# Indirect DMAs of a routed transformer block: a fixed pause before each pair, or a wait for the pair before, with a new instruction order

## The chip, the cores and the metric

The kernel runs on one core of a Trainium2 chip. The metric is the device time of one execution in microseconds (us); lower is better. The engines are named as in the profile: PE (TensorE), ACT (ScalarE), DVE (VectorE), POOL (GpSimd), SP (SyncE).

## The reference, cut to what matters

```python
x = x + 0.5 * ffn(layernorm(x))        # stage A
x = x + attention(layernorm(x))        # stage B
x = x + 0.5 * ffn(layernorm(x))        # stage C, same weights as A

def ffn(x):                            # 8 experts, each token uses its best 2
    probs = softmax(x @ gate_w.T + gate_b)
    topk_vals, topk_idx = top_k(probs, 2)
    expert_out = relu(x @ w1[e] + b1[e]) @ w2[e] + b2[e]      # for each expert e
    return sum over the two chosen of expert_out[topk_idx] * topk_vals
```

x is 16 batches x 512 tokens x 128 values in float32. Attention has 8 heads of 32, with low-rank keys and values. An expert is 128 to 256 to 128.

## The kernel before

**Stages and chunks.** A batch of 512 tokens passes through A, B and C. In A and C the batches are grouped into chunks: `A_CHUNKS = (1, 1, 2, 3, 3, 3, 3)` and `C_CHUNKS = (3, 3, 3, 3, 2, 1, 1)`. Chunks are numbered through, A has 0 to 6 and C has 7 to 13. So chunk 1 is batch 1 of A, chunk 2 is batches 2 and 3, chunk 3 is batches 4 to 6; chunk 11 is batches 12 and 13 of C, chunk 12 is batch 14. The first chunk of A and the last of C (batch 15) are dense: all experts run on all tokens. The others are routed.

**A routed chunk.** DVE and PE choose the experts and work out where each token goes (`pos`). POOL scatters the normalised tokens into rows of a DRAM buffer sorted by expert (`scat`, L1080, 4 steps a batch, each of two indirect DMAs of 128 rows x 512 bytes). SP loads the rows back in quads of up to four tiles of 128 rows (`xload`, L977) with the weights of each tile's expert (`wload`, L992). PE and ACT compute them (`xg`, `h`, `y`), DVE adds the bias, SP stores results (`ystore`, L1001). POOL gathers each token's two results into `Y` (`gat`, L1100, again 4 steps a batch of two indirect DMAs), DVE adds them to x (`comb`, L1487, 8 operations), and in C SP stores the batch (L1008). 15 batches are routed in either stage, so there are 120 `scat` steps and 120 `gat` steps.

**Attention** (stage B) of a batch needs its combine of A: `norm` (L1335), `scaled` (L1354), the transposes, q, k, v, row maxima (L1522), exponentials, products, `wo` (L1507).

**Waits around POOL.** The scatters of a chunk wait for its positions and for the loads of the chunk before, which share the DRAM buffer. Its first load waits for all its scatters. The gathers wait for all result stores of the chunk, and for a free one of two `Y` buffers, which the combine two batches back frees. A combine waits for the 4 gathers of its batch.

**Order.** Each engine's order of steps is made before the launch by a planner (`plan`). It walks a modelled time: every step has costs for its engines (`PARTS`), predecessors and a due time, and an engine that is free takes the ready step that is due first. The due times are not times of the chip, only ranks. For attention of batch b they are offsets from `FIRST_B + PERIOD * b + B_SHIFT[b]`. For a routed chunk of m batches from batch `first` (shift is its entry of `A_SHIFT` or `C_SHIFT`):

```python
if s == "A":
    experts = FIRST_B + PERIOD * first - A_LEAD - quads * A_PACE + shift
    pace, route, gather = A_PACE, experts - A_ROUTE, FIRST_B + PERIOD * first - A_LEAD + shift
else:
    norms = [FIRST_B + PERIOD * (first + j) + C_NORM + shift for j in range(m)]
    route = norms[-1] + C_ROUTE
    experts = route + C_FIRST
    pace = C_PACE
    gather = experts + quads * pace + C_GATHER
```

Quad q is due at `experts + q * pace`, scatter k at `route + 6 + 3 * k`, gather k from `gather + 3 * k`. The planner also keeps the starts of two `scat` or `gat` steps at least `GAP` apart.

**The pause.** Ahead of each `scat` and each `gat` step POOL runs `apart()`: a memset of a tile of 128 x 900 float32 that nothing reads (L1064), and a wait for its own end. It stands ahead of the step's other waits.

Of the kernel before, what the change touches and what calls it, by code (L numbers as in the profile page):

```python
# [12 lines left out]
P = 128  # L13
# [3 lines left out]
TILES, HEADS, GROUP = 4, 8, 4  # L17
# [10 lines left out]
FIRST = tuple(sum(CHUNKS[CHUNKS_OF[s][0]:c]) for s in "AC" for c in CHUNKS_OF[s])  # L28
# [4 lines left out]
W_QUADS, XS_RING, XG_RING, HG_RING, YS_RING, Y_RING, XN_RING, XF_RING, C_RING = 2, 3, 2, 4, 2, 2, 4, 1, 3  # L33
# [48 lines left out]
def split_name(b, g):  # L82
# [4 lines left out]

PERIOD, FIRST_B = 55.8, 402.13  # L90
WANTED = {"norm": -181.77, "scaled": 208.65, "xT": 64.31, ("q", 0): -348.82, ("k", 0): 20.78, ("v", 0): 70.72,
          ("v", 1): 12.14, ("q", 1): -293.5, ("k", 1): -221.42, "wo": -12.59}
GROUP_GAP, MAX_PACE, S_FIRST, S_PACE, PV, ADD, SUM = 9.85, 8.63, -152.21, 10.35, -18.04, 25.75, 122.2
A_LEAD, A_PACE, A_ROUTE, A_NORMS = 33.05, 13.07, 110.52, 4.09
C_NORM, C_ROUTE, C_FIRST, C_PACE, C_GATHER = 99.77, 26.94, 48.92, 41.1, 178.45
LOAD_AHEAD, W_AHEAD = -174.41, -91.25
B_SHIFT = [-45.94, 156.45, -395.38, -2.6, 18.62, -76.01, -24.33, -12.08, -137.74, 76.52, 14.37, -16.89, -92.14, 19.46, 125.88, 151.65]
A_SHIFT = [-140.94, -141.09, -27.92, -103, -50.64, 151.19, 77.3]
C_SHIFT = [10.97, 57.59, 46.79, 109.37, 76.9, -392.14, 364.71]
GAP = 3.6  # L100


def wanted_attention(b):
# [21 lines left out]
def wanted_experts(s, c):  # L125
# [59 lines left out]
    "load": ((("SP", 0.48),), 4.0), "logits": ((("PE", 0.9), ("DVE", 0.15)), 0.0),  # L185
    "top1": ((("DVE", 2.2), ("ACT", 0.25)), 0.0), "top2": ((("DVE", 2.0), ("ACT", 0.2)), 0.0),
    "rank1": ((("PE", 0.3), ("DVE", 0.25)), 0.0), "gate": ((("DVE", 0.9),), 0.0),
    "rank2": ((("PE", 1.0), ("DVE", 4.6)), 0.0), "scat": ((("POOL", 3.4),), 3.0),
# [3 lines left out]
    "gat": ((("POOL", 3.4),), 3.0), "comb": ((("DVE", 2.6),), 0.0), "store": ((("SP", 0.48),), 2.5),  # L192
    "weights": ((("SP", 6.5),), 3.0), "b2": ((("PE", 1.9), ("ACT", 0.48)), 0.0), "cen": ((("PE", 2.0), ("DVE", 0.75)), 0.0),
    "wqo": ((("PE", 1.0), ("ACT", 0.9), ("DVE", 0.6)), 0.0), "kv": ((("PE", 1.0), ("ACT", 0.48)), 0.0),
    "wkv": ((("PE", 0.9), ("ACT", 0.48), ("DVE", 0.6)), 0.0),
# [503 lines left out]
def macaron_kernel(nc, x, wq, wkv_down, wk_up, wv_up, wo, gate_w, gate_b, w1, b1, w2, b2, out):  # L699
# [17 lines left out]
    order = all_steps()  # L717
# [15 lines left out]
    comb_turn = {batch: i for i, batch in enumerate(combs)}  # L733
# [7 lines left out]
    with ExitStack() as ctx:  # L741
        def sb(name, shape, dt=F32):
            return ctx.enter_context(nc.sbuf_tensor(name, shape, dt))

        def sem(name):
            return ctx.enter_context(nc.semaphore(name))
# [5 lines left out]
        gw_T, gate_bias = sb("gw_T", [P, EXPERTS]), sb("gate_bias", [P, EXPERTS])  # L752
        first_wins = sb("first_wins", [P, EXPERTS])
        ident = sb("ident", [P, P])
        pause = sb("pause", [P, 900])
        ones = sb("ones", [P, P])
        minus_one = sb("minus_one", [1, P])
        earlier = sb("earlier", [P, P])
# [70 lines left out]
        gy_in = [sem(f"gy_in{i}") for i in range(Y_RING)]  # L829
        scat_in = {s: [sem(f"scat_in{s}{i}") for i in range(XN_RING)] for s in "AC"}  # L830
# [56 lines left out]
        def scattered(s, b):  # L887
            return 32 * TILES * len([old for old in range(b % XN_RING, b + 1, XN_RING) if CHUNK_OF[s][old] != DENSE[s]])
# [11 lines left out]
        def ring_count(i, ring, each=16):  # L900
            return each * (i // ring + 1)
# [113 lines left out]
        @block.gpsimd  # L1015
        def _(pool):
            n_links = 0

            def linked(ins):
                nonlocal n_links  # L1020
                n_links += 1
                ins.then_inc(pool_link, 1)
                pool.wait_ge(pool_link, n_links)

            pool.memset(minus_one[:], -1.0)
            linked(pool.memset(ident[:], 0.0))
            pool.affine_select(out=ident[:], in_=ident[:], compare_op=ALU.not_equal, fill=1.0, base=0,
                               pattern=[[-1, P]], channel_multiplier=1)
            pool.memset(ones[:], 1.0).then_inc(ident_made, 1)
            pool.memset(zeros, 0.0).then_inc(zeros_made, 1)  # L1030
            pool.memset(up_to[:], float(P))
            for e in range(EXPERTS):
                pool.memset(first_wins[:, e:e + 1], float(EXPERTS - e))
            pool.iota(slot_ints, pattern=[[P, NT_MAX]], base=0, channel_multiplier=0)
            linked(pool.memset(same_expert[:], 0.0))
            pool.tensor_copy(slot_starts[:], slot_ints)
            pool.affine_select(out=earlier[:], in_=ones[:], compare_op=ALU.is_gt, fill=0.0, base=0,
                               pattern=[[1, P]], channel_multiplier=-1)
            pool.affine_select(out=up_to[:], in_=up_to[:], compare_op=ALU.is_ge, fill=0.0, base=0,
                               pattern=[[1, EXPERTS], [-1, EXPERTS]], channel_multiplier=0)  # L1040
            for t in range(T_MAX):
                linked(pool.affine_select(out=same_expert[:], in_=same_expert[:], compare_op=ALU.not_equal, fill=1.0,
                                          base=-t * EXPERTS, pattern=[[-1, EXPERTS]], channel_multiplier=1))
            pool.tensor_copy(spread[:, 0:EXPERTS], same_expert[:])
            for t in range(T_MAX):
                last = pool.affine_select(out=spread[:, (t + 1) * EXPERTS:(t + 2) * EXPERTS], in_=same_expert[:],
                                          compare_op=ALU.is_gt, fill=0.0, base=t * EXPERTS, pattern=[[0, EXPERTS]],
                                          channel_multiplier=-1)
            last.then_inc(consts_made, 1)

            def add(at):

                m, j = divmod(at.k, GROUP)
                kt = m % TILES
                pool.wait_ge(a_done, at.count("a_done", "s", m))
                if j == 0:
                    index, g = previous_added(at.index, m // TILES)
                    wait(pool, d_full, at.count("d_full", "sum", g, index))
                pool.tensor_tensor(pairs[:, kt // 2, j, :], probs[:, kt - 1, j, :], probs[:, kt, j, :],
                                   ALU.add).then_inc(S["p_added"], 1)  # L1060

            def apart():

                linked(pool.memset(pause[:], 0.0))  # L1064

            def scat(at):

                s, c, t = at.stage, at.index, at.k
                apart()
                if t == 0:  # L1070
                    pool.wait_ge(S["pos_done"], at.count("pos_done", "rank2", 0))
                    if c == routed_chunks(s)[0]:
                        pool.wait_ge(zero_in[s], 16)
                    else:
                        for q in range(max(0, n_quads(c - 1) - XS_RING), n_quads(c - 1)):
                            i = quad_turn[s, c - 1, q]
                            pool.wait_ge(xs_in[i % XS_RING], ring_count(i, XS_RING))
                b = FIRST[c] + t // TILES
                for k in range(2):
                    pool.indirect_dma_start(out=slots[s][:], out_offset=bass.IndirectOffsetOnAxis(ap=pos[s, c % C_RING][:, k, t:t + 1], axis=0),  # L1080
                                            in_=xn[s][:, xn_place(s, b) + t % TILES, :], in_offset=None).then_inc(
                        scat_in[s][b % XN_RING], 16)

            def gat(at):

                s, b, n = at.stage, at.index, at.k
                c = CHUNK_OF[s][b]
                i = comb_turn[s, b]
                apart()
                if n == 0:  # L1090
                    if b == FIRST[c]:
                        for q in range(max(0, n_quads(c) - YS_RING), n_quads(c)):
                            j = quad_turn[s, c, q]
                            pool.wait_ge(y_out[j % YS_RING], ring_count(j, YS_RING))
                    if i >= Y_RING:
                        s0, b0 = combs[i - Y_RING]
                        pool.wait_ge(S["comb_done"], counts["comb_done", (s0, b0, "comb", 0)])
                t = (b - FIRST[c]) * TILES + n
                for k in range(2):
                    pool.indirect_dma_start(out=Y[:, i % Y_RING, k, n, :], out_offset=None, in_=results[s, c][:],  # L1100
                                            in_offset=bass.IndirectOffsetOnAxis(ap=pos[s, c % C_RING][:, k, t:t + 1], axis=0)).then_inc(
                        gy_in[i % Y_RING], 16)

            walk("POOL", {"add": add, "scat": scat, "gat": gat})


# [756 lines left out]
```

## Time and profile before

| | |
|---|---|
| Time, median of 3 runs | 1222.92 us (1222.8 to 1225.29) |
| Time of the profiled execution | 1225.29 us |
| Its span, first to last instruction | 1223.5 us |
| Busy: PE, ACT, DVE, POOL | 1150.6, 958.0, 724.7, 678.9 us |
| Mean granted PE clock | 0.946 of full speed |
| DMA, mean over the span | 165 GB/s |

Busy times are sums over one profiled execution and overlap. A busy PE may still wait inside a matmul or run at a lower clock. POOL's busy time has the pauses and the issuing of indirect DMAs, not the transfers themselves, which go on after it. The chain that ended last is the sequence of work, followed back from the last instruction, in which each piece released the next.

### The profile page before, as it was taken

To read this page: it belongs to the slowest core of one execution; us is meant where nothing else is said; L and a number is where in the kernel's file an instruction comes from. 1 tells how busy PE (TensorE), PEld (TensorE's weight loads), DVE (VectorE), ACT (ScalarE), POOL (GpSimd) and SP (SyncE) were. 2 spreads that over 40 slices of the span, in tenths; PEclk is the share of its full clock that TensorE was granted. 3 is DMA by queue.
4 is the path that set the end of the run, shared out by engine and by line. 5 is a ranking of instruction groups with operands and counts; after the bars stand their busy time and mean duration, and the time that the engine had idled before them with its cause. 6 is when DMAs were issued, how large, how long until landed. Compare 5 with 4: busy or idle time off the path is not lost.

```text
span 1223.5 us, 25810 instructions
## 1 busy us (share of the span) xinstructions
PE 1150.6 (94%) x8142; PEld 762.4 (62%) x8142; DVE 724.7 (59%) x2254; ACT 958.0 (78%) x2383; POOL 678.9 (55%) x768
## 2 busy tenths in 40 slices
PE   7989898999989989999999999999999999999896
PEld 3666576666666545676666665665766446667575
DVE  4775438666496745665555867555756636647245
ACT  4457748789898898997888888898989888888532
POOL 2035548537370887803876777881820884257646
PEclk8977888799999979999999998999999989999988
DMA  8056546456574115655677645567652144676872
GB/s 279 10 206 192 162 144 193 126 156 202 158 214 147 55 39 177 208 172 157 200 215 228 194 139 164 186 201 206 183 157 60 41 151 125 182 214 176 250 253 80
DMA packets 159882, 202.05 MB, mean 165 GB/s; under 512 B 16938, under 2 KB 103426, under 8 KB 159747
## 3 DMA queue, kind: packets, MB, share of 16 engines
q1 hardware_dynamic: 144196, 168.90, 44.8%
q0 software_dynamic: 15360, 31.49, 8.9%
q8 instruction: 67, 1.10, 0.4%
q14 instruction: 67, 0.55, 0.2%
q10 hardware_dynamic: 192, 0.02, 0.0%
HBM read 152.50 MB, written 47.84 MB: 164 GB/s over the span
## 4 chain that ended last, share of the span: by engine, by line
PE 68%; ACT 20%; DVE 4%; issue 3%; POOL 3%; DMA 2%; SPq 0%; POOLq 0%; ACTq 0%; DVEq 0%
PE psum L1568 63%; ACT probs L1173 7%; ACT psum L1182 6%; PE psum L1686 2%; DVE neg_m L1522 2%; POOL Y L1100 2%; ACT xnC L1138 1%; DMA wt<-packed 1%; ACT xnA L1138 1%; PE psum L1653 1%; ACT hg L1219 1%; POOL pause L1064 1%; ACT xnB L1138 1%; PE psum L1751 1%; ACT xg_T L1247 1%
## 5 line engine op out<-in xcount | busy, mean ns | idle before, releaser
L1522 DVE TENSOR_REDUCE neg_m<-psum 128x1 f32<-128x512 f32 x512 | 317.5, 685 | 189.4 <-PE psum L1568 188.9
L1568 PE MATMUL psum<-nat 32*128 32x512 f32 x2048 | 372.7, 667 | 2.8 <-ACT nat L1251 1.5
L1182 ACT ACTIVATE psum<-psum,neg_m 128x512 f32<-128x512 f32 x512 | 340.9, 681 | 34.5 <-DVE neg_m L1522 33.7
L1173 ACT ACTIVATE probs<-psum 128x512 f32<-128x512 f32 x512 | 266.0, 627 | 37.7 <-PE psum L1568 36.4
L1080 POOL DMA_INDIRECT slots_A<-xnA,posA x120 | 117.1, 976 | 197.9 <-DMA xs<-slots_A 64.3
L1100 POOL DMA_INDIRECT Y<-results_C,posC x120 | 115.4, 962 | 170.8 <-DMA results_C<-ys 130.9
L1064 POOL MEMSET pause<- 128x900 f32 x240 | 207.6, 865 | 0.1
L1568 PEld LDWEIGHTS psum<-xg_T,wt 128*128 128x128 f32 x1296 | 163.6, 200 | 49.7 <-ACT psum L1182 14.7
L1568 PEld LDWEIGHTS psum<-nat 32*128 32x128 f32 x2048 | 135.7, 191 | 91.7 <-issue 22.1
L1568 PE MATMUL psum<-xg_T,wt 128*128 128x128 f32 x1296 | 180.2, 290 | 7.4 <-DMA wt<-packed 3.3
L1568 PEld LDWEIGHTS psum<-wt,hg 128*128 128x128 f32 x1296 | 153.0, 193 | 27.6 <-ACT hg L1219 9.6
L1100 POOL DMA_INDIRECT Y<-results_A,posA x120 | 115.4, 962 | 93.1 <-DMA results_A<-ys 58.2
L1568 PE MATMUL psum<-wt,hg 128*128 128x128 f32 x1296 | 162.9, 279 | 3.5 <-ACT hg L1219 3.0
L1080 POOL DMA_INDIRECT slots_C<-xnC,posC x120 | 116.8, 973 | 71.7 <-DVE posC L1471 35.9
L1568 PE MATMUL psum<-m_rows,heads_one 32*128 32x512 f32 x512 | 131.2, 793 | 0.0
L1568 PE MATMUL psum<-probs,V 128*32 128x512 f32 x1024 | 119.6, 608 | 7.7 <-ACT probs L1173 7.7
L1219 ACT ACTIVATE hg<-psum 128x512 f32<-128x512 f32 (+1 forms) x168 | 97.0, 614 | 29.2 <-PE psum L1568 29.2
L1182 ACT ACTIVATION_READ_ACCUMULATOR psum<-psum,neg_m 128x1 f32 x512 | 116.4, 227 | 0.0
L1502 DVE TENSOR_TENSOR ys<-psum,wt 128x512 f32<-128x512 f32 x84 | 56.9, 677 | 87.8 <-PE psum L1568 87.8
L1568 PEld LDWEIGHTS psum<-probs,V 128*32 128x32 f32 x1024 | 33.1, 112 | 75.7 <-issue 58.3
L1568 PEld LDWEIGHTS psum<-m_rows,heads_one 32*128 32x128 f32 x512 | 37.5, 194 | 28.7 <-issue 27.5
L1247 ACT ACTIVATE xg_T<-psum 128x512 f32<-128x512 f32 x84 | 49.6, 613 | 6.5 <-PE psum L1686 6.3
(190 smaller groups left out, 1374.9 us busy)
## 6 DMA issues: line engine op xcount, KB each, us to landing
wt<-packed SPq DMA_DIRECT2D x324, 320.0 KB, 4.0
xs<-slots_A SPq DMA_DIRECT2D x36, 256.0 KB, 4.3
results_A<-ys SPq DMA_DIRECT2D x36, 256.0 KB
xs<-slots_C SPq DMA_DIRECT2D x36, 256.0 KB, 4.4
results_C<-ys SPq DMA_DIRECT2D x36, 256.0 KB
X<-in_L_attn_x_dram SPq DMA_DIRECT2D x16, 256.0 KB, 8.0
out_dram<-X SPq DMA_DIRECT2D x16, 256.0 KB, 3.9
packed<-probs SPq DMA_DIRECT2D x1, 2560.0 KB, 9.0
```

What stands on the lines that cost most here:

```text
L1064: linked(pool.memset(pause[:], 0.0))
L1080: pool.indirect_dma_start(out=slots[s][:], out_offset=bass.IndirectOffsetOnAxis(ap=pos[s, c % C_RING][:, k, t:t + 1], axis=0), in_=xn[s][: ...
L1100: pool.indirect_dma_start(out=Y[:, i % Y_RING, k, n, :], out_offset=None, in_=results[s, c][:], in_offset=bass.IndirectOffsetOnAxis(ap=pos ...
L1138: last = act.activation(xn[s][:, xn_place(s, b) + n, :], X[:, b % X_RING, n, :], ACT.Identity, bias=shift[s][:, n:n + 1], scale=rstd[s][:, ...
L1173: act.activation(probs[:, kt, j, :], at.banks()[j][:], ACT.Exp).then_inc(a_done, 1)
L1182: act.activation(at.banks()[j][:], at.banks()[j][:], ACT.Exp, bias=neg_m[:, g, n, j:j + 1], accum_out=sums[:, g, n, j:j + 1]).then_inc(S[" ...
L1219: act.activation(hg[:, i % HG_RING, 0:n, :, :].rearrange("p n u t -> p (n u t)"), bank[:, 0:n * UNITS * P], ACT.Relu).then_inc(a_done, 1)
L1247: act.activation(xg_T[:, i % XG_RING, 0:columns], a_bank(at)[:, 0:columns], ACT.Copy).then_inc(a_done, 1)
L1502: V_.tensor_tensor(ys[:, i % YS_RING, 0:len(tiles), :], bank[:, 0:len(tiles) * P].rearrange("p (i d) -> p i d", d=D), wt[:, first:first + ...
L1522: V_.tensor_reduce(neg_m[:, g, n, j:j + 1], at.banks()[j][:], AX.X, ALU.max, negate=True).then_inc(S["r_done"], 1)
L1568: return nc.tensor.matmul(dst, w, m, start=start, stop=stop)
L1686: last = nc.tensor.transpose(bank[:, tokens(n)], xs[:, i % XS_RING, n, :], ident[:])
```

## The change

`apart` takes the step and no longer runs the memset. In its place it waits for the two DMAs of the `scat` or `gat` step just ahead of this one in POOL's order to have landed. The tile `pause` goes. In the planner's costs a `scat` and a `gat` step take 2.5 of POOL instead of 3.4, `GAP` is 4.4 instead of 3.6, and all constants of the due times are different, so every engine's order of steps can differ.

```diff
-PERIOD, FIRST_B = 55.8, 402.13
+PERIOD, FIRST_B = 63.13, 306.72
-A_LEAD, A_PACE, A_ROUTE, A_NORMS = 33.05, 13.07, 110.52, 4.09
-C_NORM, C_ROUTE, C_FIRST, C_PACE, C_GATHER = 99.77, 26.94, 48.92, 41.1, 178.45
-LOAD_AHEAD, W_AHEAD = -174.41, -91.25
-B_SHIFT = [-45.94, 156.45, -395.38, -2.6, 18.62, -76.01, -24.33, -12.08, -137.74, 76.52, 14.37, -16.89, -92.14, 19.46, 125.88, 151.65]
-A_SHIFT = [-140.94, -141.09, -27.92, -103, -50.64, 151.19, 77.3]
-C_SHIFT = [10.97, 57.59, 46.79, 109.37, 76.9, -392.14, 364.71]
-GAP = 3.6
+A_LEAD, A_PACE, A_ROUTE, A_NORMS = 38.99, 16.09, 61.66, 6.02
+C_NORM, C_ROUTE, C_FIRST, C_PACE, C_GATHER = 103.6, 24.95, 22.51, 33.14, 325.7
+LOAD_AHEAD, W_AHEAD = -162.41, -47.49
+B_SHIFT = [-25.02, 86.3, -212.16, 16.52, 16.06, -100.68, 2.27, 18.71, -75.38, 28.32, 28.45, -57.8, 15.98, 3.91, 135.57, 122.22]
+A_SHIFT = [-208.77, -69.78, -15.45, -55.73, -16.27, 76.96, 38.74]
+C_SHIFT = [5.66, 55.45, 11.03, 72.97, -46.53, -297.85, 109.48]
+GAP = 4.4
...
-    "rank2": ((("PE", 1.0), ("DVE", 4.6)), 0.0), "scat": ((("POOL", 3.4),), 3.0),
+    "rank2": ((("PE", 1.0), ("DVE", 4.6)), 0.0), "scat": ((("POOL", 2.5),), 3.0),
...
-        pause = sb("pause", [P, 900])
...
-            def apart():
-                linked(pool.memset(pause[:], 0.0))
+            before = {step: old for old, step in zip(order["POOL"], order["POOL"][1:])}
+
+            def apart(at):
+                old = before.get(at.step)
+                if old and old[2] == "scat":
+                    s, c, t = old[0], old[1], old[3]
+                    b = FIRST[c] + t // TILES
+                    pool.wait_ge(scat_in[s][b % XN_RING], scattered(s, b) - 32 * (TILES - 1 - t % TILES))
+                if old and old[2] == "gat":
+                    i = comb_turn[old[:2]]
+                    pool.wait_ge(gy_in[i % Y_RING], ring_count(i, Y_RING, 32 * TILES) - 32 * (TILES - 1 - old[3]))
...
-                apart()
+                apart(at)
```

The offsets of the attention's steps (`WANTED` and the line with `GROUP_GAP`) and the costs of `gat` change in the same way.

## Rows read from the trace of the kernel before

**Rows 1.** The page, busy us (share of the span) and instructions.
```profile
PE 1150.6 (94%) x8142; PEld 762.4 (62%) x8142; DVE 724.7 (59%) x2254; ACT 958.0 (78%) x2383; POOL 678.9 (55%) x768
```

**Rows 2.** The page, the chain that ended last, shares by engine.
```profile
PE 68%; ACT 20%; DVE 4%; issue 3%; POOL 3%; DMA 2%; SPq 0%; POOLq 0%; ACTq 0%; DVEq 0%
```

**Rows 3.** Groups of POOL: busy us, mean ns | idle before it.
```profile
L1064 POOL MEMSET pause<- 128x900 f32 x240 | 207.6, 865 | 0.1
...
L1100 POOL DMA_INDIRECT Y<-results_C,posC x120 | 115.4, 962 | 170.8 <-DMA results_C<-ys 130.9 <-issue 18.3 <-POOL pause L1064 14.1
```

**Rows 4.** Windows: us, then busy us (instructions) by engine.
```profile
core 0: us, PE busy (x) PEld busy (x) DVE busy (x) ACT busy (x) POOL busy (x), PEclk, DMA share, GB/s
61.00:245.00 184.00, 166.28 (x1036) 117.62 (x1034) 109.54 (x397) 125.52 (x320) 100.97 (x108) 0.83 0.55 171
...
569.00:831.00 262.00, 257.07 (x1957) 171.10 (x1949) 162.98 (x455) 226.80 (x564) 201.76 (x216) 0.98 0.63 190
1150.00:1170.00 20.00, 14.00 (x101) 10.63 (x100) 4.25 (x20) 5.79 (x13) 5.39 (x6) 0.82 0.93 312
...
1200.00:1224.00 24.00, 13.34 (x86) 10.28 (x84) 13.43 (x41) 3.58 (x6) 12.40 (x14) 0.86 0.19 61
```

**Rows 5.** The chain that ended last, from 1100 us: start us, us, what.
```profile
1169.62 5.27 DMA results_C<-ys
...
1175.72 0.96 POOL Y L1100
```

**Rows 6.** POOL in order of time, the end: start us, us, instruction [idle before].
```profile
1209.45 0.96 POOL L1100 DMA_INDIRECT Y<-results_C,posC  x1 [0.27 <-POOL pause L1064]
...
1211.67 0.86 POOL L1064 MEMSET pause<- 128x900 f32 x1
1212.80 0.96 POOL L1100 DMA_INDIRECT Y<-results_C,posC  x1 [0.27 <-POOL pause L1064]
1214.06 0.95 POOL L1100 DMA_INDIRECT Y<-results_C,posC  x1 [0.30 <-issue]
```

**Rows 7.** DVE in order of time, combines and the last attention's output.
```profile
247.65 2.31 DVE L1487 SCALAR_TENSOR_TENSOR X<-Y,gateA,X 128x128 f32<-128x128 f32 x8
...
483.20 2.30 DVE L1487 SCALAR_TENSOR_TENSOR X<-Y,gateA,X 128x128 f32<-128x128 f32 x8
...
873.64 2.31 DVE L1487 SCALAR_TENSOR_TENSOR X<-Y,gateA,X 128x128 f32<-128x128 f32 x8
...
1157.02 0.69 DVE L1507 TENSOR_TENSOR X<-psum,X 128x512 f32<-128x512 f32 x1 [6.02 <-PE psum L1568]
...
1216.71 2.31 DVE L1487 SCALAR_TENSOR_TENSOR X<-Y,gateC,X 128x128 f32<-128x128 f32 x8 [1.47 <-DMA Y<-results_C,posC]
```

**Rows 8.** POOL in order of time, single indirect DMAs from 165 to 1087 us.
```profile
165.23 1.01 POOL L1080 DMA_INDIRECT slots_A<-xnA,posA  x1 [18.03 <-DMA xs<-slots_A]
...
230.69 0.95 POOL L1100 DMA_INDIRECT Y<-results_A,posA  x1 [0.30 <-issue]
...
486.25 0.96 POOL L1100 DMA_INDIRECT Y<-results_A,posA  x1 [1.66 <-DVE X L1487]
...
854.82 0.96 POOL L1100 DMA_INDIRECT Y<-results_A,posA  x1 [23.84 <-DMA results_A<-ys]
...
1086.95 0.97 POOL L1080 DMA_INDIRECT slots_C<-xnC,posC  x1 [0.30 <-issue]
```

**Rows 9.** SP in order of time, the first load of chunk 11.
```profile
1089.28 0.38 SPq L977 DMA_DIRECT2D xs<-slots_C  x1
```

**Rows 10.** DVE in order of time, one gate operation near the end.
```profile
1177.29 1.53 DVE L1425 TENSOR_SCALAR gateC<-rs 128x4 f32<-128x4 f32 x1
```

**Rows 11.** POOL in order of time, beside it.
```profile
1177.93 0.86 POOL L1064 MEMSET pause<- 128x900 f32 x1
```

**Rows 12.** DVE groups (busy us, mean ns) and one line's durations (min/median/max ns).
```profile
L1335 DVE TENSOR_SCALAR vepsC<-mvC 128x4 f32<-128x4 f32 x16 | 7.1, 445 | 0.6
...
L1335 DVE TENSOR_SCALAR vepsA<-mvA x16: 169/170/1583, 4.9 to 650.3; 128x4 f32<-128x4 f32 x16
```

More of the change, by code:

```diff
@@ L83, in split_name @@
     return "rsplit" if by_rows(b, g) else "msplit"
-PERIOD, FIRST_B = 55.8, 402.13
-WANTED = {"norm": -181.77, "scaled": 208.65, "xT": 64.31, ("q", 0): -348.82, ("k", 0): 20.78, ("v", 0): 70.72,
-          ("v", 1): 12.14, ("q", 1): -293.5, ("k", 1): -221.42, "wo": -12.59}
-GROUP_GAP, MAX_PACE, S_FIRST, S_PACE, PV, ADD, SUM = 9.85, 8.63, -152.21, 10.35, -18.04, 25.75, 122.2
-A_LEAD, A_PACE, A_ROUTE, A_NORMS = 33.05, 13.07, 110.52, 4.09
-C_NORM, C_ROUTE, C_FIRST, C_PACE, C_GATHER = 99.77, 26.94, 48.92, 41.1, 178.45
-LOAD_AHEAD, W_AHEAD = -174.41, -91.25
-B_SHIFT = [-45.94, 156.45, -395.38, -2.6, 18.62, -76.01, -24.33, -12.08, -137.74, 76.52, 14.37, -16.89, -92.14, 19.46, 125.88, 151.65]
-A_SHIFT = [-140.94, -141.09, -27.92, -103, -50.64, 151.19, 77.3]
-C_SHIFT = [10.97, 57.59, 46.79, 109.37, 76.9, -392.14, 364.71]
-GAP = 3.6
+PERIOD, FIRST_B = 63.13, 306.72
+WANTED = {"norm": -127.24, "scaled": 40.38, "xT": 39.47, ("q", 0): -250.29, ("k", 0): 5.18, ("v", 0): 54.98,
+          ("v", 1): -13.77, ("q", 1): -143.65, ("k", 1): -160.17, "wo": 17.86}
+GROUP_GAP, MAX_PACE, S_FIRST, S_PACE, PV, ADD, SUM = 10.95, 8.34, -55.65, 6.64, -21.51, 20.92, 60.72
+A_LEAD, A_PACE, A_ROUTE, A_NORMS = 38.99, 16.09, 61.66, 6.02
[5 more added lines that the diff above has]
+GAP = 4.4
 def wanted_attention(b):
@@ L191 @@
     "y": ((("PE", 1.75), ("DVE", 0.65)), 0.0), "ystore": ((("SP", 0.48),), 4.2),
-    "gat": ((("POOL", 3.4),), 3.0), "comb": ((("DVE", 2.6),), 0.0), "store": ((("SP", 0.48),), 2.5),
+    "gat": ((("POOL", 2.5),), 3.0), "comb": ((("DVE", 2.6),), 0.0), "store": ((("SP", 0.48),), 2.5),
     "weights": ((("SP", 6.5),), 3.0), "b2": ((("PE", 1.9), ("ACT", 0.48)), 0.0), "cen": ((("PE", 2.0), ("DVE", 0.75)), 0.0),
@@ L1088, in gat @@
                 i = comb_turn[s, b]
-                apart()
+                apart(at)
                 if n == 0:
```

## The prediction, made before the changed kernel ran

> **What bounds the kernel now.** I read the page first: its busy table, then the shares of the chain that ended last. The reader is to see that TensorE (PE) is busy 94% of the span and holds 68% of the chain, and that POOL, which issues every scatter and gather, has 3% of it [rows 1, 2]. So the kernel is bound by PE where nothing starves it. The profile's sum: span 1223.5 us, time of that execution 1225.29 us, so 1.8 us lie around the span; the median of the three runs, 1222.92 us, is 2.4 us below it. My sum is made against 1225.29 and then lowered by 2.4.
>
> POOL's groups come next [rows 3]. A step (`scat` or `gat`) is one pause of 865 ns and two indirect DMAs of about 0.96 us. The stretches by window [rows 4] show how full POOL's queue is: 72 steps (216 instructions, three a step) in the 262 us from 569 to 831, and 36 in the 184 us from 61 to 245, where PE is granted only 0.83 of its clock. Last I read the end of the chain [rows 5]: from 1169.62 us on it is not PE. Results of the last chunk but one land, then POOL issues 12 gathers without a break, the last lands, and VectorE (DVE) combines and the store goes out. PE is busy 14.0 of the 20 us from 1150 and 13.3 of the last 24 [rows 4].
>
> **The price of a step.** Start to start, a step takes 1212.80 - 1209.45 = 3.35 us, and the next step's first DMA begins 1.14 us after the last one's end: 0.87 for the pause and 0.27 for its link [rows 6]. The change takes both away and waits for the landing.
> - Gather: the last one's second DMA starts at 1214.06 and the combine that waits for it at 1216.71, 2.65 us later [rows 6, 7]. The landing is thus about 1.7 us after the DMA's end at 1215.01.
> - Scatter: the last second DMA of a chunk starts at 1086.95 [rows 8], and SyncE, which waits for it, starts the load at 1089.28 [rows 9]: 1.36 us after its end at 1087.92.
> - Reaction of POOL to a semaphore of another engine: a combine ends at 483.20 + 2.30 = 485.50 [rows 7], the gather behind it starts at 486.25 [rows 8], 0.75 us. The bound below is the 0.27 after the pause; the bound above is the 0.83 between the landing at 1174.89 (1169.62 + 5.27) and 1175.72 [rows 5]. I take 0.75, because the new wait is of that kind.
>
> So the gap grows from 1.14 to 1.7 + 0.75 = 2.4 us for a gather (+1.25; 0.8 with the low reaction, 1.35 with the high) and to 1.36 + 0.75 = 2.1 for a scatter (+1.0; 0.5 to 1.05). POOL's 240 steps take 120 x 4.6 + 120 x 4.35 = 1074 us in place of 806. Less work on POOL, more time in its queue.
>
> The rows make the gather land later than the scatter. The Trainium skill ("DMA: Bandwidth & Descriptors", Anatomy of one DMA) says that a DMA from this queue costs about 2.0 us plus its bytes over 436 GB/s, and that the receipt is slowest when HBM is written. For 64 KB that is an estimated 2.15 us from issue, for which the rows have 2.65 and about 2.3; by the page the gather's step would grow by about 0.75 instead of 1.25, and the sum below by some 5 us less in its last stage.
>
> **The end.** The 12 gathers have 11 gaps: 11 x 1.25 = 13.9 us (8.8 with the low reaction), all on the chain. Against it stands the new order. Due times: the experts of chunk 11 (batches 12 and 13, six quads) were due from 402.13 + 13 x 55.8 + 99.77 + 76.9 + 26.94 + 48.92 = 1380, 41.1 apart, to 1586, and are due from 306.72 + 13 x 63.13 + 103.6 - 46.53 + 24.95 + 22.51 = 1232, 33.14 apart, to 1398. The last attention was due at 402.13 + 15 x 55.8 + 151.65 = 1391 and is due at 306.72 + 15 x 63.13 + 122.22 = 1376. So chunk 11's quads, which ran beside or behind the last attention, go ahead of it, and their gathers can start earlier than 1175.72. But PE must do the same work: what comes out of the tail delays the attention that the tail also waits for. Its idle time there is 6.0 + 10.7 = 16.7 us, so the new order can give at most that. I take a gain of 6 and get +8 (from -8 to +14).
>
> **The start.** In the same order: scatters of chunk 1 (3 gaps) and chunk 2 (7 gaps) are in series, since chunk 2 waits for chunk 1's loads and chunk 3 for chunk 2's, +10; then POOL issues 12 scatters and 8 gathers without a break from 165.23 [rows 8], 12 x 1.0 + 8 x 1.25 = +22. The last gather of batch 3, issued at 230.69, lands 2.65 later at 233.3 and is combined at 247.65 [rows 7, 8]: 14 us of cover. So 32 - 14 = 18 us late at worst. Attention of batch 3 is queued behind it, and PE's idle time in 61 to 245 is already 184 - 166 = 18 us. The due times keep the order here (by the same formulas the scatters of chunk 3 are due from 280 both times, the gathers of batches 2 and 3 from 453, now 379). PE has quads of chunks 2 and 3 to fill part of the gap: I take +6, bounds 0 and 18.
>
> **The middle.** From 569 to 831 POOL waits only 262 - 72 x 3.36 = 20 us. With 36 of each kind the 72 steps cost 36 x 2.25 = 81 more, so the queue would be 61 us behind at 831. The wait of 23.84 before 854.82 [rows 8] absorbs 24, the four gathers there add 5: batch 13's attention would get its input 42 us late, of which 5 are covered (landing at 868.8, combine at 873.64 [rows 7]). So 37 us at worst. PE has other quads to work on, and the plan is made with a spacing of 4.4 in place of 3.6, so its order expects slow steps. Averaged, POOL's 1074 us are 88% of the span, where 806 were 66%. I take +5, bounds 0 and 37.
>
> **DVE.** While POOL works, small DVE operations stall: the TENSOR_SCALAR at 1177.29 took 1.53 us and ended at 1178.82, as the pause did (1177.93 + 0.86 = 1178.79) [rows 10, 11]. Its like, vepsC, averages 445 ns where vepsA's median is 170 [rows 12]. There are 96 of this kind (L1335 and L1354, three stages of 16 batches): at most 96 x 0.275 = 26 us of stall. The pause has 208 of POOL's 679 busy us [rows 1, 3], a third, so some 9 us go with it, and DVE holds 4% of the chain [rows 2]: I take -1, bounds 0 and -9. This agrees with the Trainium skill ("SBUF — State Buffer", Who interferes with whom): DVE's two-port modes (tensor_scalar, copy, cast) and GpSimd lock each other out for the whole instruction. It is the rule that speaks for the change: without the pauses that lock is gone for 208 us.
>
> SyncE, ScalarE and PE issue the same instructions. The freed tile (3.6 KB a partition) costs nothing. The waits add no instruction that computes.
>
> **Sum:** 1225.3 + 8 + 6 + 5 - 1 = 1243.3, less 2.4: 1241 us.
>
> **Rivals.**
> 1. The new order pays more than the waits cost (faster). Mechanism: chunk 11's quads ahead of the last attention. It decides from the point where the last 12 gathers start more than 14 us before 1175.72, and the start and the middle lie within their cover. The tail alone gives up to -8, DVE -1 to -3: 1225.3 - 10 - 2.4 = 1213. For it: PE's 16.7 idle us at the end and a clock of 0.82 and 0.86 there [rows 4], the stalls of rows 10. Against it: PE's work is the same, and POOL's is tightly packed.
> 2. POOL's queue becomes the bound in the middle (slower still). The middle term is then half to all of 37 instead of 5: 1254 to 1273, in the middle 1263. For it: 72 steps in 262 us, which at 4.5 us want 324. Against it: POOL waits long elsewhere (1223.5 us less 806 leaves 417), and the order was remade.
> 3. Nothing to be measured: the 12 gathers start 14 us earlier and take 14 us more, the rest is covered: 1223. The change surely does what it says, since a gather lands 1.7 us after its DMA's end and the pause is only 0.87 long; with landings below 1.1 us there would be nothing to see.
>
> **How the numbers follow.** My forecast (1228 to 1255) has 0.48, rival 1 has 0.23, rival 2 has 0.17, rival 3 has 0.12. No change from a fast run, within 0.2%, is 1220.5 to 1225.4, about what a measurement of this kernel can tell. Faster takes rival 1: 0.23. Same takes two thirds of rival 3, 0.08; the rest of it ends just above. Slower: 0.48 + 0.17 + 0.04 = 0.69. For eight in ten the range goes down to rival 1's 1213 and up to 1265, which leaves the far half of each rival out. The likeliest one's own range is 1228 to 1255.
>
> **What will show it.** Price of a step: starts of first DMAs 4.6 apart for gathers and 4.35 for scatters, in a burst; under 4.0 would make POOL's reaction the error. End: the time from the first of the last unbroken gathers to the last landing; 12 of them take 54 us, not 41. Start: batch 3's combine later than 247.65. Middle: POOL's waits between 569 and 831 gone, and PE's busy share there below 98%. DVE: vepsC near 300 ns. The prediction is wrong if the gathers for the last three batches are no longer in one burst and the last attention's output is added no later than at 1157.02 [rows 7], or if PE's clock from 61 to 245 rises well above 0.83.

## The result, and the profile after

The changed kernel takes 1302.43 us (median of 4 runs, 1295.76 to 1309.6), the kernel before 1222.86 us beside it (1215.18 to 1225.29). The ratio is 1.066, 95% interval 1.058 to 1.075: 6.6% slower. The direction was forecast; the 1241 us and the range up to 1265 were not. The profiled run of the kernel before, 1225.29 us, is its slowest, some 8 us above the medians of 1217 to 1218 that stand beside the experiments, so a delay read against its trace is up to that much too small.

The page of the changed kernel, busy us and then the shares of the chain that ended last, by engine and by line (span 1298.5 us):
```profile
PE 1177.9 (91%) x8142; PEld 777.1 (60%) x8142; DVE 698.0 (54%) x2254; ACT 959.0 (74%) x2383; POOL 469.2 (36%) x528
...
DMA 41%; PE 18%; POOL 15%; issue 14%; ACT 5%; DVE 5%; SPq 1%; POOLq 0%; DVEq 0%; ACTq 0%
PE psum L1577 17%; DMA Y<-results_A,posA 13%; DMA slots_C<-xnC,posC 10%; DMA slots_A<-xnA,posA 9%; POOL Y L1109 8%; DMA Y<-results_C,posC 7%; POOL slots_C L1089 4%; POOL slots_A L1089 3%; ACT probs L1182 2%; DVE neg_m L1531 2%; ACT psum L1191 2%; DMA results_C<-ys 1%; DVE X L1496 1%; SPq L991 1%; DMA wt<-packed 1%
```
Read it against [rows 1, 2]. POOL is busy 210 us less (the pauses), and its queue now holds most of the chain: 13 + 10 + 9 + 7 = 39% are landings of scatters and gathers and 15% POOL, where PE had 68% and POOL 3%.

What POOL waited for, in the changed kernel (us in total, times, longest):
```profile
POOL Y L1109 <- DMA Y<-results_A,posA: 166.7, 56, 5.5
POOL Y L1109 <- DMA Y<-results_C,posC: 141.0, 51, 5.9
POOL slots_A L1089 <- DMA slots_A<-xnA,posA: 125.0, 53, 4.8
POOL slots_C L1089 <- DMA slots_C<-xnC,posC: 116.1, 54, 4.2
```
A gather's landing costs more than a scatter's, and some cost far more than the average. POOL in order of time, loaded and in the quiet last stretch, against [rows 6], and then the windows from the pair's second DMA to the next step for one loaded and one quiet gap, columns as in [rows 4]:
```profile
888.49 0.95 POOL L1109 DMA_INDIRECT Y<-results_A,posA  x1 [4.08 <-DMA Y<-results_A,posA]
889.75 0.95 POOL L1109 DMA_INDIRECT Y<-results_A,posA  x1 [0.30 <-issue]
896.20 0.95 POOL L1109 DMA_INDIRECT Y<-results_A,posA  x1 [5.50 <-DMA Y<-results_A,posA]
...
1279.44 0.95 POOL L1109 DMA_INDIRECT Y<-results_C,posC  x1 [1.90 <-DMA Y<-results_C,posC]
1280.70 0.95 POOL L1109 DMA_INDIRECT Y<-results_C,posC  x1 [0.30 <-issue]
1283.48 0.95 POOL L1109 DMA_INDIRECT Y<-results_C,posC  x1 [1.83 <-DMA Y<-results_C,posC]
```
```profile
889.75:896.20 6.45, 6.45 (x50) 2.38 (x49) 2.48 (x4) 5.74 (x14) 0.95 (x2) 1.00 0.76 231
1280.70:1283.48 2.78, 0.00 (x0) 0.00 (x0) 2.00 (x7) 0.00 (x0) 0.95 (x2) 1.00 0.19 47
```
The gap ahead of a step, which was 1.14 us in every unbroken run, is 1.83 to 1.90 behind a gather in the quiet last stretch (a step of 1283.48 - 1279.44 = 4.04) and up to 5.88 elsewhere. In all, 232 gaps (first DMA's start less the last one's end) ended with a landing. The 126 behind a scatter have a median of 1.61 and a mean of 2.27 us, the 106 behind a gather 2.67 and 2.88.

The long gaps lie where the DMA engines are busy. From the start of the pair's second DMA to the next step's start, their mean share was under 0.3 for 37 gathers, whose gaps average 1.96 us, and above 0.8 for 42 gathers, whose gaps average 3.80. For scatters the same two groups average 1.74 (69 of them) and 3.45 (30). This is a reading of one trace; no run changed the load alone.

The windows of the changed kernel, columns as in [rows 4]:
```profile
61.00:245.00 184.00, 165.43 (x1066) 114.00 (x1066) 99.66 (x375) 130.18 (x325) 63.84 (x66) 0.86 0.52 162
569.00:831.00 262.00, 243.53 (x1790) 158.19 (x1792) 147.56 (x444) 212.43 (x529) 102.12 (x106) 0.95 0.56 168
```
Against [rows 4]: from 569 to 831 PE is busy 93% instead of 98%, and POOL issued 53 steps where it had issued 72. DVE's last attention output and one line's durations (min/median/max ns), against [rows 7] and [rows 12]:
```profile
1220.85 0.69 DVE L1516 TENSOR_TENSOR X<-psum,X 128x512 f32<-128x512 f32 x1 [9.92 <-PE psum L1577]
...
L1344 DVE TENSOR_SCALAR vepsC<-mvC x16: 169/170/190, 154.9 to 1222.9; 128x4 f32<-128x4 f32 x16
```
The last attention is 64 us later than at 1157.02, so most of the 75 us of span are lost before the tail.

### The profile page after: what moved, and what is told of

It reads as the page before. It is cut to its first block, busy times and chain, and to the rows that moved or that the text cites. A ratio compares the mean times of both kernels' runs of the same rounds, so it can differ in the third digit from the quotient of the medians.

```text
span 1298.5 us, 25565 instructions
## 1 busy us (share of the span) xinstructions
PE 1177.9 (91%) x8142; PEld 777.1 (60%) x8142; DVE 698.0 (54%) x2254; ACT 959.0 (74%) x2383; POOL 469.2 (36%) x528
## 4 chain that ended last, share of the span: by engine, by line
DMA 41%; PE 18%; POOL 15%; issue 14%; ACT 5%; DVE 5%; SPq 1%; POOLq 0%; DVEq 0%; ACTq 0%
PE psum L1577 17%; DMA Y<-results_A,posA 13%; DMA slots_C<-xnC,posC 10%; DMA slots_A<-xnA,posA 9%; POOL Y L1109 8%; DMA Y<-results_C,posC 7%; POOL slots_C L1089 4%; POOL slots_A L1089 3%; ACT probs L1182 2%; DVE neg_m L1531 2%; ACT psum L1191 2%; DMA results_C<-ys 1%; DVE X L1496 1%; SPq L991 1%; DMA wt<-packed 1%
## 5 line engine op out<-in xcount | busy, mean ns | idle before, releaser
L1577 PE MATMUL psum<-nat 32*128 32x512 f32 x2048 | 397.4, 676 | 19.3 <-DVE xT_l L1378 6.5
L1577 PEld LDWEIGHTS psum<-nat 32*128 32x128 f32 x2048 | 147.7, 194 | 121.7 <-issue 33.3
L1577 PE MATMUL psum<-wt,hg 128*128 128x128 f32 x1296 | 169.3, 285 | 18.3 <-DVE ys L1511 9.9
L1577 PEld LDWEIGHTS psum<-wt,hg 128*128 128x128 f32 x1296 | 158.0, 198 | 45.8 <-ACT psum L1191 12.0
L1577 PEld LDWEIGHTS psum<-xg_T,wt 128*128 128x128 f32 x1296 | 157.6, 193 | 43.9 <-ACT probs L1182 12.3
L1577 PE MATMUL psum<-xg_T,wt 128*128 128x128 f32 x1296 | 173.9, 282 | 5.8 <-DMA wt<-packed 3.9
L1577 PE MATMUL psum<-m_rows,heads_one 32*128 32x512 f32 x512 | 139.0, 817 | 0.0
L1496 DVE SCALAR_TENSOR_TENSOR X<-Y,gateA,X 128x128 f32<-128x128 f32 x120 | 34.3, 347 | 69.8 <-DMA Y<-results_A,posA 69.1
L1695 PE MATMUL psum<-ident,xs 128*128 128x128 f32 x324 | 49.1, 282 | 15.9 <-DMA xs<-slots_C 15.8
```

Of the source, the lines that this page charges most:

```text
L1496: last = V_.scalar_tensor_tensor(out=X[:, b % X_RING, n, :], in0=Y[:, i % Y_RING, k, n, :], scalar=gate[s, CHUNK_OF[s][b] % C_RING][:, k, ...
L1577: return nc.tensor.matmul(dst, w, m, start=start, stop=stop)
L1695: last = nc.tensor.transpose(bank[:, tokens(n)], xs[:, i % XS_RING, n, :], ident[:])
```

## Experiments

Each ratio is against runs of the kernel before on the same chip, whose medians were 1217 to 1218 us. "Old order" is that of the kernel before.

### The wait alone, the order alone

`a1_wait_old_order`: the kernel before with nothing changed but `apart`; the cut lines are those of `apart(at)` under "The change".
```diff
-                linked(pool.memset(pause[:], 0.0))
+                ...
```


> The wait for the pair ahead, in the order and with the planner's constants of the kernel before. Queue theory (POOL's queue of 240 steps is what got longer and became the bound; the order matters little): 1280 to 1320 us, close to the changed kernel's 1302, and POOL's gaps between steps of about 2.3 us for scatters and 3.0 for gathers as in its trace. Order theory (the new order is what costs): 1225 to 1245 us, the sum that the prediction made for the waits alone at the start and the end.

Measured: 1367.05 us, ratio 1.124 (1.121 to 1.127), +149 us. Slower than the changed kernel itself, and above what either theory gave.

`a2_pause_new_order`: the changed kernel with `pause` and the old `apart()`.


> The changed kernel's order and constants, with the pause back in place of the wait. Queue theory: within 2% of the kernel before, 1205 to 1245 us, since a step takes 3.36 us again. Order theory: 1290 to 1305 us, like the changed kernel.

Measured: 1231.73 us, ratio 1.012 (1.010 to 1.014). The two parts do not add. The new order costs 14 us with the pause, and it saves 1367 - 1302 = 65 us with the wait. The wait costs 149 us in the old order and 71 in the new one. (The 1302 was measured beside a kernel before of 1223, not 1218; by the ratios the saving is 70 us and the wait costs 66 in the new order.) So the slowdown is the wait's, and the new order covers about half of it.

### The pace, without any wait for a landing

`a3_double_pause` and `b1_pause_at_wait_pace`, old order:
```diff
+                for _ in range(2):
-                linked(pool.memset(pause[:], 0.0))
+                    linked(pool.memset(pause[:], 0.0))
```
with a tile of 900 and of 1080 elements.


> The kernel before with two pauses ahead of each step, so that every step takes 4.5 us whatever the DMAs do. Queue theory: 239 x 1.14 = 272 us more in POOL's queue, where the changed kernel's gaps add 353: 1265 to 1295 us. Theory of the long single waits (landings of up to 6 us behind other transfers hurt, the mean pace is covered): no more than 1245 us, as no gap here is longer than 2.3 us.

> The kernel before with two pauses of 1080 elements ahead of each step: a gap of about 2.4 us always, which is the mean gap of the old order under the wait (1367 us). Queue theory (only the summed queue time counts): 1345 to 1370 us; the two pauses of 900, 0.90 us dearer a step, cost 89 us, so 1.25 us cost at least 123. Theory that the wait hurts by something else too (its longest gaps fall where the machine is loaded, just where POOL is late): no more than 1345 us.

`b4_half_pause`: one pause of 450 elements.
```diff
-        pause = sb("pause", [P, 900])
+        pause = sb("pause", [P, 450])
```


> The kernel before with a pause of 450 elements: a gap of about 0.7 us in place of 1.14, 0.43 us less a step. If POOL's queue is on the path of the kernel before only at its end: 11 x 0.43 = 5 us less, 1213 us. If the queue is felt all over, as the 89 us for 0.90 us more a step suggest: up to 40 us less, 1178 to 1200 us.

Measured, with the gap ahead of a step and PE's busy time and mean granted clock from each trace:

| old order with | gap, us | time, us | ratio (95% interval) | PE busy, us | PE clock |
|---|---|---|---|---|---|
| half pause | 0.77 | 1214.36 | 0.998 (0.995 to 1.001) | 1145.1 | 0.953 |
| pause (before) | 1.14 | 1217 to 1218 | 1 | 1150.6 | 0.946 |
| two pauses of 900 | 2.04 | 1306.71 | 1.073 (1.068 to 1.077) | 1172.5 | 0.926 |
| two pauses of 1080 | 2.35 | 1367.47 | 1.126 (1.121 to 1.132) | 1195.9 | 0.905 |
| the wait | mean 2.39 | 1367.05 | 1.124 (1.121 to 1.127) | 1198.0 | 0.908 |

Two pauses of 900 came out above what either theory gave, two of 1080 where the queue theory had them, and the half pause where the queue is felt only at the end. The last two rows speak for the length of POOL's queue as what counts about the wait. A fixed gap of the same mean gives the same time, though no gap is long. One rival is left. The two pauses of 1080 also make DVE's stalls (below) worse than ever (DVE is busy 735.9 us, with the wait 700.0), and a cost of these could make up for one of the long single waits. DVE holds 5% of that chain, and no run takes the two apart. The chains of the two kernels, b1 and then a1, could be followed for 98% and 70% of the span:
```profile
POOL 52%; PE 20%; issue 10%; DMA 6%; DVE 5%; ACT 3%; SPq 2%; POOLq 0%; DVEq 0%; ACTq 0%
```
```profile
DMA 32%; issue 13%; POOL 13%; PE 8%; DVE 2%; ACT 1%; SPq 1%; POOLq 0%; DVEq 0%; ACTq 0%
```
The table also shows a knee near the pace of the kernel before. A shorter gap gave nothing measurable. From 1.14 to 2.04 each us added to POOL's queue (239 gaps x 0.90 = 215) cost 0.41 us of time, and from 2.04 to 2.35 (74 us) 0.82 us.

Its last two columns show that a part of the cost is not waiting. PE computes the same 8142 matmuls, but idles more, is granted less of its clock, and so is busy 45 us longer with two pauses of 1080 and 47 us longer with the wait, of some 149. How much of this lies in the time was not taken apart.

### Where along the kernel it costs

Three kernels have the wait only ahead of some of the 240 steps, and the pause ahead of the others; old order.
```diff
+                if not 229 <= at_turn[at.step] < 240:      # 1 to 36; 96 to 167
+                    linked(pool.memset(pause[:], 0.0))
+                    return
```


> The kernel before, with the wait in place of the pause only ahead of the last 11 steps. The changed kernel's trace has gathers 4.1 us apart in its quiet last stretch, against 3.35: 11 x 0.75 = 8 us more, some 1231 us. The prediction's price of 1.25 a gap (a slow reaction of POOL) would give 1237 us. If the tail is covered by the dense chunk: 1223.

> The kernel before, with the wait in place of the pause only ahead of steps 1 to 36, the start up to batch 3's gathers. The prediction's term for the start: +6, at worst +18, so 1224 to 1236 us. Queue theory with the gaps now measured (about 1.3 us more a step, 36 steps, 14 us of cover): +20 to +33, 1238 to 1251 us.

> The kernel before, with the wait in place of the pause only ahead of steps 96 to 167, the stretch from 569 to 831 us of the kernel before. The prediction's term for the middle: +5, at worst +37, since POOL's own waits were to absorb the rest: 1222 to 1254 us. Feedback theory (what POOL waits for is made from POOL's earlier steps, so a late step makes the wait late too, not shorter; in the old order under the full wait these steps fell from 38 to 100 us behind): +50 to +65, 1267 to 1282 us.

Measured: the last 11 steps 1228.59 us, ratio 1.008 (1.005 to 1.011), +10; the first 36 steps 1231.72 us, 1.014 (1.009 to 1.018), +15; the 72 in the middle 1285.76 us, 1.057 (1.053 to 1.062), +69. The start is within the prediction's bound and below the queue theory's range, the middle is above every range. The three make 94 of 149; the other 55 belong to the other 121 steps, or to the stretches not adding up, which no run tells apart. In the first of the three the 11 gaps sum to 23.8 us in place of 12.5, which accounts for the +10.

The middle is where the prediction failed, and the trace of c1 (the 72 steps) says why. These are POOL's long waits in the kernel before, in order of time:
```profile
569.39 0.99 POOL L1100 DMA_INDIRECT Y<-results_C,posC  x1 [49.54 <-DMA results_C<-ys]
...
945.21 0.96 POOL L1100 DMA_INDIRECT Y<-results_C,posC  x1 [50.36 <-DMA results_C<-ys]
...
1061.91 1.01 POOL L1080 DMA_INDIRECT slots_C<-xnC,posC  x1 [35.95 <-DVE posC L1471]
...
1175.72 0.96 POOL L1100 DMA_INDIRECT Y<-results_C,posC  x1 [19.45 <-DMA results_C<-ys]
```
and these are the same steps, and the one of [rows 8] at 854.82, in c1:
```profile
566.13 0.98 POOL L1114 DMA_INDIRECT Y<-results_C,posC  x1 [47.89 <-DMA results_C<-ys]
...
918.48 0.96 POOL L1114 DMA_INDIRECT Y<-results_A,posA  x1 [11.46 <-DMA results_A<-ys]
...
1007.20 0.96 POOL L1114 DMA_INDIRECT Y<-results_C,posC  x1 [48.74 <-DMA results_C<-ys]
...
1122.31 1.01 POOL L1094 DMA_INDIRECT slots_C<-xnC,posC  x1 [34.38 <-DVE posC L1485]
...
1234.97 0.96 POOL L1114 DMA_INDIRECT Y<-results_C,posC  x1 [18.30 <-DMA results_C<-ys]
```
c1 enters the stretch 3 us ahead, is 76 us behind at its last step and 918.48 - 854.82 = 64 behind after the wait that follows. From there every step has the pause again, and POOL still waits 48.74, 34.38 and 18.30 us in the old places. It is 62, 60 and 59 us behind there. This idle time absorbs next to nothing, since what POOL waits for has become late as well: results are made from rows that POOL scattered, and from attention that waited for POOL's gathers, in engines whose order is fixed. PE was starved in the same stretch; its window in c1, against 257.07 us busy at a clock of 0.98 in [rows 4]:
```profile
569.00:831.00 262.00, 226.04 (x1569) 144.06 (x1569) 129.50 (x382) 184.21 (x460) 105.38 (x110) 0.92 0.50 150
```
With the wait ahead of every step the same waits do shrink. The first and the third of the list in a1:
```profile
607.57 0.98 POOL L1109 DMA_INDIRECT Y<-results_C,posC  x1 [32.29 <-DMA results_C<-ys]
...
1053.54 0.95 POOL L1109 DMA_INDIRECT Y<-results_C,posC  x1 [44.77 <-DMA results_C<-ys]
```
So a wait takes up only what POOL loses between feeding the work that it waits for and coming back to wait: in c1 the steps after 918 have their old gaps and lose nothing more, in a1 there are slower steps ahead of every wait. What POOL had lost before it fed that work is in the awaited result already.

### Two pairs at once

`b2_wait_two_back`: old order, no pause, and a step waits for the step two back. Each step of a batch counts on a semaphore of its parity.
```diff
+            before = {step: old for old, step in zip(order["POOL"], order["POOL"][2:])}
...
+                    pool.wait_ge(scat_in[s][b % XN_RING][t % 2], scattered(s, b) - 32 * (1 - t % TILES // 2))
...
+                    pool.wait_ge(gy_in[i % Y_RING][old[3] % 2], ring_count(i, Y_RING, 16 * TILES) - 32 * (1 - old[3] // 2))
```


> The kernel before, no pause, and the wait is for the step two back, so that two pairs may be under way. Its semaphores are doubled (one for the even and one for the odd steps of a batch). Queue theory: a landing takes 4.1 to 5 us from a step's start, two at once make a step of 2.5 to 2.9 us, below the 3.36 of before, so 1195 to 1215 us. Theory that transfers at once slow each other: landings double and nothing is won, 1218 us or more.

> The changed kernel's order, but the wait is for the step two back. Queue theory: the 71 us that the wait costs in this order go, and it ends like the new order with the pause (1232) or a little below it, as the two-back wait did in the old order (-6): 1220 to 1235 us. If a wait on landings costs by itself, whatever the pace: above 1250.

Measured: 1210.52 us in the old order, ratio 0.995 (0.992 to 0.998), the lowest of all here, though its interval meets that of the half pause; 1225.59 us in the new one, 1.006 (1.004 to 1.009). Two pairs under way do not slow each other to the point of loss. POOL in b2, part of a run of gathers:
```profile
656.38 0.95 POOL L1109 DMA_INDIRECT Y<-results_A,posA  x1 [0.31 <-issue]
659.53 0.95 POOL L1109 DMA_INDIRECT Y<-results_A,posA  x1 [2.19 <-DMA Y<-results_A,posA]
660.78 0.95 POOL L1109 DMA_INDIRECT Y<-results_A,posA  x1 [0.30 <-issue]
662.04 0.95 POOL L1109 DMA_INDIRECT Y<-results_A,posA  x1 [0.30 <-issue]
```
Of 239 steps 146 start 0.3 us after the end of the one ahead, and the mean step in an unbroken run is 2.8 to 2.9 us. With POOL that quick, PE has 71% of the chain again:
```profile
PE 71%; ACT 20%; DVE 4%; issue 3%; DMA 2%; SPq 1%; ACTq 0%; DVEq 0%
```
So a wait for a landing is not bad by itself. What costs is to allow only one pair under way, since a step is then as long as a landing.

`c3_two_back_gap_2p8` and `c4_two_back_gap_3p2`: b2 with the planner told of the faster steps.
```diff
-GAP = 3.6
+GAP = 2.8      # 3.2
-"scat": ((("POOL", 3.4),), 3.0), "gat": ((("POOL", 3.4),), 3.0)
+"scat": ((("POOL", 2.5),), 3.0), "gat": ((("POOL", 2.5),), 3.0)
```


> The two-back wait with the kernel before's due times, but the planner told of it: GAP 2.8 and 2.5 of POOL a step. POOL's order differs at 131 of 240 places, PE's at 850 of 929. If a plan made for the true pace is better: below 1210 us. If an order made from due times that were chosen for another pace is simply another order: 1210 to 1240.

> As the run before, with GAP 3.2. The same two expectations: below 1210 if the plan's pace is what matters, 1210 to 1240 if it is another order by chance.

Measured: 1250.62 us, ratio 1.027 (1.023 to 1.031), and 1247.18 us, 1.024 (1.017 to 1.031). Both are slower than b2 by 37 to 40 us and above both expectations. A truer pace in the plan did not give a better order with the old due times. Why these two orders are worse was not looked into.

## Why the prediction was wrong, by its own steps

**Direction and mechanism.** The direction was right: less work on POOL, more time in its queue, slower. The forecast's picture, a cost at the two ends and a covered middle, was not. What came was the mechanism of rival 2, the queue as the bound in the middle, to which I gave 0.17 and 1254 to 1273 us; it is 1302.

**The price of a step.** A fifth too low in sum, and wrong in its parts. POOL's reaction of 0.75 us was taken from a case where POOL had been waiting for a combine. After a landing in a quiet stretch the whole gap is 1.83 to 1.90, of which the landing is 1.7, so the reaction is some 0.2, at the low bound of 0.27. The landings, in turn, were taken from a quiet tail and from loads' starts, and under load they last longer. Behind scatters the gap grew by 1.13 us against my +1.0, behind gathers by 1.74 against +1.25. Over the 232 gaps that is 327 us of queue, where I had 268 for all; the 353 in an expectation above was read from a part of them. The +0.75 a gather that I had worked out from the Trainium skill ("DMA: Bandwidth & Descriptors", Anatomy of one DMA) is what the quiet stretch shows (1.85 - 1.14 = 0.71), though by chance: its 2.15 us from issue to landing is half a us short of the 2.65 in the trace, and my reaction was half a us long.

**The end.** +8 with a bound of +14. The wait costs 10 us there in the old order. In the changed kernel the end of the span lies 77.6 us behind the last attention's output (1298.5 - 1220.85), before 66.5: +11. The gain of 6 from an earlier start of the gathers did not come: the last 12 start 1240.55 - 1220.85 = 19.7 us behind the attention's output, before 18.7.

**The start.** +6 with a bound of +18. The wait on 36 steps costs 15 in the old order. The +10 of the first two chunks did not arrive: POOL's 18.03 us of waiting before 165.23 took it up, and in b3 that step starts at 160.0. The burst behind it is what costs. Batch 3's combine came at 264.98 in the changed kernel and at 257.47 in b3 instead of 247.65, after DVE had waited 8.6 and 8.2 us for its gathers. I counted on quads that PE could do meanwhile, and largely it had them: from 61 to 300 PE is busy 215.96 us in the changed kernel and 212.29 in b3, before 217.83. PE's clock from 61 to 245 was 0.86, before 0.83.

**The middle, the step that failed.** I took +5, at worst +37, and let POOL's waits absorb its delay ("The wait of 23.84 before 854.82 absorbs 24"). 72 steps there cost 69 us in the old order. Their queue grew by 89 us, near my 81; the cover is what I had wrong. The wait of 23.84 gave 12 us, all later ones 5 together (64 behind at 918, 59 at 1235), and the quads that PE was to work on instead did not suffice: PE was busy 226 of the 262 us, before 257. I also had no term at all for the other 121 steps, to which up to 55 us of the old order's 149 belong.

**The new order.** I used its due times only in the tail. Its effect under the wait, 65 us saved against the old order, is larger than any of my terms. In the changed kernel POOL's longest waits for results or positions after 245 us are 20.9, 11.7 and 22.1 us, where they are 32.3, 44.8 and 24.5 in a1, the old order under the same wait, and 49.5, 50.4 and 36.0 before. The order hands POOL other steps while results are made. That this is where the 65 us come from, and why it costs 14 us with the pause, is my reading of these waits; no run shows it.

**DVE.** vepsC's mean fell from 445 to 171 ns, more than my 300, and DVE is busy 27 us less, where I let 9 go with the pause. This agrees with the Trainium skill ("SBUF — State Buffer", Who interferes with whom). It bought nothing that can be measured: b1, where vepsC took 670 ns and DVE was busy 735.9 us, is as fast as a1 with 700.0. My -1 stands within the noise.

## What to carry to other kernels

A wait of a queue for something made from its own earlier work covers only what the queue loses after it has fed that work, not the delay from before: follow one batch around the whole loop before a wait is counted as cover. A queue at two thirds of the span behind a PE at 94% was already at its knee here: slower steps cost 0.4 to 0.8 of every us added, faster ones gave about half a per cent. Where a landing has to limit what is under way, wait for the transfer before the last, and judge a new order only together with the pace that it was made for.

## What the runs showed of the hardware that I had not expected

Small DVE operations of the TENSOR_SCALAR kind nearly stopped stalling when the memsets went, though POOL issued as many indirect DMAs as before: of 16 `vepsC` the longest took 190 ns in the changed kernel, 382 in a1 and 399 in b2, where before it was 1.17 us, and 1.58 for `vepsA` [rows 12]. And a gather's landing, 1.7 us after its DMA's end in the quiet tail, came more than 5 us after it at times in the middle, where the DMA engines were busy. Two pairs under way at once did not undo the gain of overlapping them: a step took 2.8 to 2.9 us instead of 4.6 on average (b2 against a1).
